# A mixture layer's gate and top-2 routing, moved from the front and attention phases into the mixture phase

## The diff under test

The gate matmuls of layer 1 leave the front phase and become the first instructions of TensorE in the mixture phase, all 16 tiles in one go. The bias and the 13 routing operations move to VectorE's stream of the mixture phase, behind the reciprocal of the softmax sums and ahead of the first update of x. The transpose of w is issued after output(0) instead of after hidden(0), and waits for w. Buffers and semaphores move along; layer 0 is unchanged.

```diff
--- before.py
+++ after.py
@@ -166,11 +166,12 @@
                     last = nc.tensor.matmul(pv[:, k % 2, i * P:(i + 1) * P], S.xnT[:, t * P:(t + 1) * P],
                                             S.wv[layer], start=True, stop=True)
                 last.then_inc(v_proj, 1)
-                for i in range(CT):
-                    t = CT * k + i
-                    last = nc.tensor.matmul(gp[:, t * E:(t + 1) * E], S.xnT[:, t * P:(t + 1) * P],
-                                            S.gate_w[:, layer, :], start=True, stop=True)
-                last.then_inc(gated, 1)
+                if first:
+                    for i in range(CT):
+                        t = CT * k + i
+                        last = nc.tensor.matmul(gp[:, t * E:(t + 1) * E], S.xnT[:, t * P:(t + 1) * P],
+                                                S.gate_w[:, 0, :], start=True, stop=True)
+                    last.then_inc(gated, 1)
             if first:
                 pe.wait_ge(picked, 1)
                 nc.tensor.matmul(tp[:, 0, 0:P], picks, S.ranks[:, P:2 * P], start=True, stop=True
@@ -339,11 +340,6 @@
                 finish(2 * k + 1)
             if first:
                 route()
-            else:
-                dve.wait_ge(gated, CHUNKS)
-                nc.vector.tensor_tensor(S.logit[:], gp[:, 0:NT * E].rearrange("p (t e) -> p t e", e=E),
-                                        S.gate_b[:, 1, :].unsqueeze(1).to_broadcast([P, NT, E]), ALU.add).then_inc(routed, 1)
-                dve.wait_ge(routed, 1)
             dve.wait_ge(v_done, CHUNKS)
 
         @block.gpsimd
@@ -478,9 +474,6 @@
         negmax = sb("negmax", [P, 2, 2 * BT])
         negmax2 = sb("negmax2", [P, 2 * BT])
         if weights is not None:
-            E = EXPERTS
-            tie, pick, left, pick2 = (sb(n, [P, NT, E]) for n in ("tie", "pick", "left", "pick2"))
-            mx = sb("mx", [P, 4, NT])
             blocks = weights.shape[1] // FP4 // 2
             fp4_tmp = {n: sb(n, [P, blocks * FP4]) for n in ("u", "magic")}
             fp4_tmp.update({n: sb(n, [P, blocks]) for n in ("inv", "big")})
@@ -952,22 +945,6 @@
                 dve.wait_ge(scaled, 7 + EXPERTS)
             if weights is not None:
                 own = Order(nc, ctx, dve, f"{name}_dve")
-                spread = lambda a: a.unsqueeze(2).to_broadcast([P, NT, E])
-
-                def best(i, src, out):
-
-                    own.step(nc.vector.tensor_reduce(mx[:, i, :], src[:], AX.X, ALU.max))
-                    own.step(nc.vector.tensor_tensor(tie[:], src[:], spread(mx[:, i, :]), ALU.is_ge))
-                    own.step(nc.vector.tensor_tensor(tie[:], tie[:], S.falling[:].unsqueeze(1).to_broadcast([P, NT, E]),
-                                                     ALU.mult))
-                    own.step(nc.vector.tensor_reduce(mx[:, i + 1, :], tie[:], AX.X, ALU.max))
-                    own.step(nc.vector.tensor_tensor(out[:], tie[:], spread(mx[:, i + 1, :]), ALU.is_equal))
-
-                best(0, S.logit, pick)
-                own.step(nc.vector.scalar_tensor_tensor(left[:], pick[:], -3e38, S.logit[:], ALU.mult, ALU.add))
-                best(2, left, pick2)
-                own.step(nc.vector.tensor_tensor(pick[:], pick[:], pick2[:], ALU.add))
-                own.step(nc.vector.tensor_tensor(S.w[:], S.logit[:], pick[:], ALU.mult))
                 for i in range(2):
                     part = weights[:, i * blocks * FP4:(i + 1) * blocks * FP4]
                     own.step(fp4_steps(nc, own, part, part, blocks, fp4_tmp))
@@ -1175,7 +1152,7 @@
                 sp.wait_ge(returned[i], 16)
 
 
-def moe_phase(nc, S, name, w1, b1, w2, b2):
+def moe_phase(nc, S, name, w_gate, gate_bias, w1, b1, w2, b2):
 
     CH = 512
     CT = CH // P
@@ -1187,7 +1164,9 @@
     with nc.cleanup_on_exit(), ExitStack() as ctx:
         sb = lambda n, s, d=F32: ctx.enter_context(nc.sbuf_tensor(f"{name}_{n}", s, d))
         sem = lambda n: nc.alloc_semaphore(f"{name}_{n}")
-        w = S.w
+        logit, tie, pick, left, pick2, w = (
+            sb(n, [P, NT, E]) for n in ("logit", "tie", "pick", "left", "pick2", "w"))
+        mx = sb("mx", [P, 4, NT])
         wT = sb("wT", [P, P])
         wE = sb("wE", [E, TOK])
         hid = sb("hid", [P, 2, CH])
@@ -1201,14 +1180,19 @@
         filled, sums_loaded, inverted, inverse_stored, inverses_loaded, divided, product, projected = (
             sem(n) for n in ("filled", "sums_loaded", "inverted", "inverse_stored", "inverses_loaded", "divided", "product",
                              "projected"))
-        (w_turned, wT_ready, w_stored, wE_loaded, h_full, h_done, y_full, b_full, b_empty,
+        (gated, w_ready, w_turned, wT_ready, w_stored, wE_loaded, h_full, h_done, y_full, b_full, b_empty,
          added) = (sem(n) for n in (
-             "w_turned", "wT_ready", "w_stored", "wE_loaded", "h_full", "h_done", "y_full",
+             "gated", "w_ready", "w_turned", "wT_ready", "w_stored", "wE_loaded", "h_full", "h_done", "y_full",
              "b_full", "b_empty", "added"))
         block = ctx.enter_context(nc.Block())
 
         @block.tensor
         def _(pe):
+            for t in range(NT):
+                last = nc.tensor.matmul(gp[:, t * E:(t + 1) * E], S.xnT[:, t * P:(t + 1) * P], w_gate,
+                                        start=True, stop=True)
+            last.then_inc(gated, 1)
+
             def hidden(i):
                 c, e = pairs[i]
                 if i >= HB:
@@ -1246,13 +1230,16 @@
                 last.then_inc(product, 1)
 
             hidden(0)
-            nc.tensor.transpose(gp[:, 0:P], w[:].rearrange("p t e -> p (t e)"), S.ident[:]).then_inc(w_turned, 1)
             for i in range(len(pairs)):
                 if i + 1 < len(pairs):
                     hidden(i + 1)
                 output(i)
                 if i in PROJECT:
                     project(PROJECT.index(i))
+                if i == 0:
+                    pe.wait_ge(w_ready, 1)
+                    nc.tensor.transpose(gp[:, P:2 * P], w[:].rearrange("p t e -> p (t e)"), S.ident[:]
+                                        ).then_inc(w_turned, 1)
                 if i % E == E - 2:
                     second_bias(i // E)
 
@@ -1288,11 +1275,32 @@
 
         @block.vector
         def _(dve):
+            own = Order(nc, ctx, dve, f"{name}_dve")
+            spread = lambda a: a.unsqueeze(2).to_broadcast([P, NT, E])
+
+            def best(i, src, out):
+
+                own.step(nc.vector.tensor_reduce(mx[:, i, :], src[:], AX.X, ALU.max))
+                own.step(nc.vector.tensor_tensor(tie[:], src[:], spread(mx[:, i, :]), ALU.is_ge))
+                own.step(nc.vector.tensor_tensor(tie[:], tie[:], S.falling[:].unsqueeze(1).to_broadcast([P, NT, E]),
+                                                 ALU.mult))
+                own.step(nc.vector.tensor_reduce(mx[:, i + 1, :], tie[:], AX.X, ALU.max))
+                own.step(nc.vector.tensor_tensor(out[:], tie[:], spread(mx[:, i + 1, :]), ALU.is_equal))
+
             nc.vector.memset(inverses[:], 1.0).then_inc(filled, 1)
-            dve.wait_ge(w_turned, 1)
-            nc.vector.tensor_copy(wT[:], gp[:, 0:P]).then_inc(wT_ready, 1)
             dve.wait_ge(sums_loaded, 16)
             nc.vector.reciprocal(inverse[:], sums[:]).then_inc(inverted, 1)
+            dve.wait_ge(gated, 1)
+            own.step(nc.vector.tensor_tensor(logit[:], gp[:, 0:NT * E].rearrange("p (t e) -> p t e", e=E),
+                                             gate_bias.unsqueeze(1).to_broadcast([P, NT, E]), ALU.add))
+            best(0, logit, pick)
+            own.step(nc.vector.scalar_tensor_tensor(left[:], pick[:], -3e38, logit[:], ALU.mult, ALU.add))
+            best(2, left, pick2)
+            own.step(nc.vector.tensor_tensor(pick[:], pick[:], pick2[:], ALU.add))
+            nc.vector.tensor_tensor(w[:], logit[:], pick[:], ALU.mult).then_inc(w_ready, 1)
+            dve.wait_ge(w_ready, 1)
+            dve.wait_ge(w_turned, 1)
+            nc.vector.tensor_copy(wT[:], gp[:, P:2 * P]).then_inc(wT_ready, 1)
             done = 0
             for i, (c, e) in enumerate(pairs):
                 dve.wait_ge(y_full, i + 1)
@@ -2382,12 +2390,11 @@
             attention_phase(nc, S, "a0", False, late_loads(S, I), sort=True)
             experts_and_projection(nc, S, "m0")
         layer0.close()
-        S.logit = early("logit", [P, NT, EXPERTS])
-        S.w = early("w", [P, NT, EXPERTS])
         if 1 in layers:
             front_phase(nc, S, "s1", 1, S.xn)
             attention_phase(nc, S, "a1", True, weights=S.wfp[:])
-            moe_phase(nc, S, "m1", S.w1_1, S.b1[:], S.w2_1, S.b2_1[:])
+            moe_phase(nc, S, "m1", S.gate_w[:, 1, :], S.gate_b[:, 1, :], S.w1_1,
+                      S.b1[:], S.w2_1, S.b2_1[:])
         first_half.close()
         if 2 in layers:
             second_phase(nc, S, "f2")
```

## The program it belongs to

```python
def _L1_ffn_ref(x, W_gate, b_gate, W1, b1, W2, b2):
    scores = xf @ W_gate + b_gate
    topk_val, topk_idx = jax.lax.top_k(scores, TOP_K)          # TOP_K = 2
    onehot = jax.nn.one_hot(topk_idx, N_EXPERTS, dtype=xf.dtype)
    w = jnp.einsum('nk,nke->ne', topk_val, onehot)
    h = jax.nn.relu(jnp.einsum('nd,edh->neh', xf, W1) + b1)
    y = jnp.einsum('neh,ehd->ned', h, W2) + b2
    out = jnp.einsum('ned,ne->nd', y, w)
```

## Where the time went without the edit

| what | before |
|---|---|
| time, median of 3 runs | 1086.35 us (1085.69 to 1089.26) |
| the profiled execution: its time, its span | 1089.26 us, 1087.4 us |
| busy TensorE / VectorE / ScalarE / GpSimd | 84% / 75% / 57% / 20% of the span |
| granted clock of TensorE, mean of the profiled execution | 0.915 |
| front of layer 1, attention, mixture phase | from 499.7, 538.0 and 820.7 us |

### One profiled run, no edit

One profiled execution on the slowest core, in us unless ns is written; L12 is line 12 of the kernel. 1 busy time (PEld: TensorE's weight loads), 2 busy tenths in 40 slices (PEclk: granted clock), 3 DMA queues, 4 the chain that ended last, 5 costly groups with the idle time before them and its releaser, 6 DMA issues. The chain is left out here.

```text
span 1087.4 us, 22538 instructions
## 1 busy us (share of the span) xinstructions
PE 917.7 (84%) x8695; PEld 479.2 (44%) x8695; DVE 819.4 (75%) x1642; ACT 617.0 (57%) x1286; POOL 216.8 (20%) x235
## 2 busy tenths in 40 slices
PE   5279999998999998994399999999999987676698
PEld 4112222222222233893245455555456865554368
DVE  6599999997999951555497887777844569798687
ACT  4307888876888866542416776776653236233362
POOL 3003031623530311450200211112210002022122
PEclk9658999998999989996759999999998998989799
DMA  4542333443245210011770433332100000000001
GB/s 136 184 99 74 70 93 84 89 81 101 71 109 176 74 24 7 28 33 50 255 152 19 99 100 83 96 90 71 47 7 12 1 1 1 1 1 1 3 6 35
DMA packets 62195, 72.45 MB, mean 67 GB/s; under 512 B 21032, under 2 KB 46625, under 8 KB 62074
## 3 DMA queue, kind: packets, MB, share of 16 engines
q1 hardware_dynamic: 53162, 53.19, 19.1%
q0 software_dynamic: 7872, 16.91, 5.8%
q10 hardware_dynamic: 1056, 0.91, 0.3%
HBM read 44.98 MB, written 18.16 MB: 58 GB/s over the span
## 5 line engine op out<-in xcount | busy, mean ns | idle before, releaser
L875 ACT ACTIVATE a_probs<-a_ebank 128x512 f32<-128x512 f32 (+3 forms) x896 | 436.0, 555 | 201.1 <-PE a_ebank L752 105.4
L919 DVE TENSOR_REDUCE a_negmax<-a_mbank 128x1 f32<-128x1024 f32 (+4 forms) x640 | 488.1, 815 | 76.8 <-PE a_mbank L731 37.0
L724 PE MATMUL a_mbank<-a_moving,a_still 48*128 48x512 bf16 (+4 forms) x1280 | 263.6, 379 | 40.9 <-DMA a_bias_a<-trow 17.3
L752 PE MATMUL a_ebank<-b_moving,b_still 50*128 50x512 bf16 (+4 forms) x1280 | 267.2, 361 | 14.9 <-ACT a_probs L875 13.8
L775 PE MATMUL a_acc<-a_probs,a_slot_v 128*32 128x512 f32 (+3 forms) x1792 | 222.9, 570 | 1.1 <-ACT a_probs L875 1.1
L752 PEld LDWEIGHTS a_ebank<-b_moving,b_still 58*64 58x64 bf16 (+1 forms) x1280 | 84.0, 101 | 245.6 <-ACT a_probs L875 196.9
L724 PEld LDWEIGHTS a_mbank<-a_moving,a_still 56*64 56x64 bf16 (+1 forms) x1280 | 70.4, 103 | 107.9 <-DVE a_negmax L919 63.0
L761 PE MATMUL a_ebank<-a_bias_b,anti 64*64 64x176 bf16 (+4 forms) x1728 | 86.0, 228 | 0.0
L761 PEld LDWEIGHTS a_ebank<-a_bias_b,anti 64*64 64x64 bf16 x1728 | 68.3, 108 | 8.9 <-issue 0.2
L731 PE MATMUL a_mbank<-a_bias_a,anti 64*64 64x176 bf16 (+3 forms) x576 | 65.3, 239 | 0.0
L775 PEld LDWEIGHTS a_acc<-a_probs,a_slot_v 128*32 128x32 f32 x1792 | 35.5, 108 | 52.9 <-issue 41.3
(11 more groups left out here) (355 smaller groups left out, 1166.5 us busy)
## 6 DMA issues: line engine op xcount, KB each, us to landing
a_slot_v<-vo SPq DMA_DIRECT2D x16, 512.0 KB
stack<-s_parts SPq DMA_DIRECT2D x16, 384.0 KB, 2.6
b_moving<-stack SPq DMA_DIRECT2D x64, 96.0 KB
b_still<-stack SPq DMA_DIRECT2D x32, 192.0 KB
a_still<-stack SPq DMA_DIRECT2D x62, 96.0 KB, 2.6
a_moving<-stack SPq DMA_DIRECT2D x62, 96.0 KB, 2.5
expert<-in_expert_rows POOLq DMA_DIRECT2D x8, 578.0 KB
stack<-s_parts SPq DMA_DIRECT2D x16, 256.0 KB, 3.0
```

Source lines behind the costliest of these rows:

```text
L724: last = nc.tensor.matmul(mbank[COLS * c:COLS * (c + 1), bank, lo - left:hi - left], S.a_still[rows, pr, at[c]:at[c] + COLS], S.a_moving[r ...
L752: last = nc.tensor.matmul(ebank[COLS * c:COLS * (c + 1), s % NE, lo:512], S.b_still[rows, buf, pr, at:at + COLS], S.b_moving[rows, buf, h, ...
L875: nc.scalar.activation(probs[:, g % 2, j, lows[g]:512], ebank[:, s % NE, lows[g]:512], ACT.Exp).then_inc(p_full, 1)
L919: nc.vector.tensor_reduce(to[:, at:at + 1], mbank[:, (index - 1) % NM, 0:right - left], AX.X, ALU.max, negate=True).then_inc(m_empty, 1)
```

## Forecast, written ahead of the run

Stores were taken to bound the front of layer 1, TensorE the attention tail and mixture phase. Late output(1) 5.6 plus clock risk 0.5 minus gains 0.4 made 5.7 us: 1092.0 us, range 1088.5 to 1096.0 us.

## On the chip

The edit cost 0.61% of the run time.

In the runs that compare the two on one chip, the changed kernel took 1095.55 us (median of 6) and the kernel before 1087.81 us; the ratio is 1.0061, with a 95% interval of 1.0034 to 1.0090. The ratio is estimated over all runs of both kernels and is not the quotient of the two medians: it stands for 6.6 us, while the medians lie 7.7 us apart. Slower was forecast, at 1092.0 us against 1086.35 us (ratio 1.0052). The profiled execution of the changed kernel took 1095.3 us with a span of 1093.4 us and a mean granted clock of 0.914.

A forecast was written before the change was run, and what follows sets the result against it.

The forecast's parts named there:

- What was removed gave nothing: Front of layer 1 and attention tail: taking out gate matmuls and the 4.15 us routing chain gains 0.2 us each.
- The gate matmuls at the head: Head of the mixture phase: 32 instructions, about 24 at the low clock and 8 at the high, end near 827.5 us.
- Bias and routing behind them: Mixture phase, after the gate matmuls: 4.5 us in all on VectorE, giving w at 832.0 us.
- TensorE's stand and its clock: Before the transpose of w: a stand of nearly 2 us may drop the clock, costing 2 to 3 us; 0.5 us taken.
- The sum: Whole kernel: output(1) 5.6 us late, plus 0.5 us clock risk, minus 0.4 us gained, 5.7 us slower.
- The strongest way to the other side: Gate matmuls end near 825 us, front and tail give about 1 us each: sum 1 to 2 us; same 0.13.

## Review

### Why the prediction was right, and where its sum was off

The main cause is the chain put ahead of the first update in the mixture phase, and its larger part is the gate matmuls. Added alone to the kernel before, the 16 gate matmuls made it 0.52% slower (0.27% to 0.76%) and the mixture phase 5.35 us longer, of the 9.37 us that the phase grew under the whole change. The whole change cost 0.61% (0.34% to 0.90%). Read in TensorE's time, the 9.37 us are 6.9 us of more work, the gate matmuls (what the clock gave back ahead of the stand and took behind it about cancels), and 2.5 us of standing idle until the routing had given w. With the routing alone moved, the phase grew by 2.56 us, of which 2.12 us were such a stand. The routing's part rests on these profiles: by the ratios alone, moving the routing only (0.21%, from 0.01% faster to 0.43% slower) is not clear of nothing, and the whole change is not clear of the gate matmuls by themselves.

**What was removed gave nothing: right but for 0.4 us.** The forecast took 0.2 us each for the front and the attention tail. The front of layer 1 took 38.32 us before and 38.36 us after, with 2.3 us less TensorE work in it; in the kernel before, VectorE's last operation there ended at 533.46 us, the last stores were issued from 533.29 us on, and the next phase began only at 538.05 us, when they had landed. The attention from the last gathering of softmax sums on took 36.43 us in all six kernels, the two that have the 4.15 us routing chain of VectorE in it and the four that do not: the routing had stood in time in which nothing waited for VectorE.

**The gate matmuls at the head: right, for a reason partly wrong.** They were to end 6.8 us into the phase, 24 of 32 instructions at the low clock and 8 at the high one. They ended at 6.9 us, but all at the low clock: 6.96 us for 32, 0.22 us each, a little faster than the 0.24 us taken from eight 128-column matmuls. The granted clock was still 0.50 when they ended and rose 9.7 us into the phase.

**Bias and routing behind them: the term that was mis-sized.** 4.5 us was taken from the chain's old place, 4.15 us and one operation more; it took 6.46 us. One operation that compares two tiles in SBUF took 2.25 us instead of 0.29 us, while GpSimd multiplied the attention's output by the inverted softmax sums, its division of the tile vo (823.74 to 826.09 us, the operation ending at 826.24 us). With that division held back until w was ready, the operation took 0.29 us and w came 1.95 us earlier. The operation's old price was right for its old place, where GpSimd worked on no tile beside it: between 774.5 and 807.3 us of the kernel before it had no tile operation. The Trainium skill, "SBUF — State Buffer", section "Who interferes with whom", says that a VectorE instruction with two SBUF inputs contends with a GpSimd instruction that reads SBUF, and that the port pair the two engines share is an exclusive lock; this trace agrees: the VectorE operation began 0.25 us after GpSimd's and ended 0.15 us after it.

**TensorE's stand and its clock: a risk named at 2 to 3 us and weighed at 0.5 us; in the profiled execution it came.** TensorE stood 2.46 us before the transpose of w, the granted clock went from 1.00 to 0.50, and the two groups of matmuls behind it took 1.92 and 1.52 us where 1.02 and 1.05 us are their times at the high clock, 1.4 us more. When only the routing was moved, a stand of 2.12 us did the same, and that phase grew by 2.56 us instead of the 1.3 us expected of that kernel. When added matmuls filled the stand, the clock stayed at 1.00 and the two groups took 1.02 and 1.05 us, though the clock had risen 3 us later there. In all six profiles together, the clock fell between two matmuls of the phase in the two with a stand, and in none of the four in which TensorE worked on. That ties the fall to the stand; what the fall costs in total time no run isolates. The Trainium skill, "TensorE: Matmul & The Clock Gate", section "What's actually happening", describes the clock gate as having two levels set by recent activity; the rows agree as to the levels, 0.50 and 1.00.

**The sum.** Output(1) was to start 5.6 us late and started 8.9 us late (15.53 against 6.64 us into the phase): 1.95 us more for the VectorE operation that met GpSimd, 0.2 us in the steps around it, and 1.1 us for the clock, low again behind the stand: from w to output(1) it took 2.0 us, not the 0.9 us forecast. From output(1) on TensorE sets the pace and nothing was won back, as forecast (the second bias did not wait for its later weights): 8.9 us late at output(1), 9.4 us at the end of the phase. The forecast total of 5.7 us lies in the measured interval, 3.7 to 9.8 us of 1087.81 us, and the measured 6.6 us is close to it. That closeness is in part luck: in the profiled pair the phase grew by 9.4 us where the forecast had 6.1 us for it. The profile's 9.4 us in one phase and this 6.6 us are not in conflict: 9.4 us lies in the interval too, and the time at which the clock rises moves from one execution to the next (9.7, 12.7 and 12.8 us into the phase in three kernels that begin it alike), so one profile does not fix a phase's mean. In the profiled pair itself the executions differ by 6.0 us, because the stage ahead of the front of layer 1, which the change leaves alone, was 5.4 us shorter; why is open, and in the six profiles together that stage took 492.6 to 499.7 us.

**The strongest way to the other side did not come.** In it the clock was to rise early under the gate matmuls; in all four profiles that begin the phase with them it was 0.50 until they were done. Nor did the shorter front and attention tail give about 1 us each: they gave 0.0 us.

What stays open: the attention before its tail was 1.0 to 1.2 us longer in the three profiles without gate matmuls in the front (247.2 to 247.4 us) than in the three with them (246.2 to 246.4 us). The rows show a wait of 0.5 us on a DMA in one place of it, and why that is so stays open. The front was 0.0 to 1.1 us shorter in them (38.0 to 38.4 against 38.3 to 39.2 us), so the two together give no gain.

### What to carry to other kernels

Work that fills an engine's idle time costs nothing where it stands; moved to the head of a phase where TensorE and VectorE wait for its result, it costs whatever of its chain no other work of the phase covers (here w came 13.5 us into the phase, and the phase grew by 9.4 us). Before such a move, find which engine sets the length of the stage that gets shorter (here the landing of stores, and an engine other than VectorE, so nothing was gained) and lay the moved chain end to end in the new stage (here 6.9 us of TensorE's matmuls and then 6.5 us of VectorE's operations). Take an operation's price from the new neighbourhood: look up what GpSimd does at that time, and whether TensorE will stand.

### What the runs showed of the hardware

A VectorE operation on two SBUF tiles of 128x128 took 2.25 us (2.16 us in the kernel whose stand was filled with matmuls) beside a 2.35 us GpSimd product of two SBUF tiles, and 0.29 us without it; the updates of x, with one tile in PSUM, took their usual 1.12 us for four beside the same product when only the routing was moved and the product came later.

During 32 gate instructions in a row, 7.0 us with TensorE busy throughout, the granted clock stayed at 0.50 in four profiles of four, and rose 9.7, 9.9, 12.7 and 12.8 us into the phase. Where the phase began with hidden(0) instead, the clock rose after 6.1 us (the kernel before) and 3.1 us (routing alone moved). Behind stands of 2.46 and 2.12 us it had fallen from 1.00 to 0.50. That work of TensorE can leave the clock low for 7 us had not been expected, and the runs do not show what in it does so.
